# Spreading the closing products of the first query half over sixteen steps of attention

### What is the reference?

```python
x = x + linear_attention(layernorm(x))     # 16 heads of 64, no softmax
x = x + ffn(layernorm(x))                  # x @ weight.T + pooled @ disha
x = x + attention_b(layernorm(x))          # 16 heads of 16, rope, causal softmax:
#   ctx = softmax(mask(q @ k.T / 4)) @ v ;  return ctx @ wo_w + wo_b
x = x + ffn(layernorm(x))                  # the last layer
# x: (2, 2048, 256) float32
```

### What was edited?

The last block begins at step 80. Before, ctx, wo, turn and ffn of the first half stand at steps 81 to 84, and ctx, wo and turn of the second half at 85 to 87. After, the first half's stand at 73, 76, 77 and 81, and the second half's at 84, 86 and 88. The first of the two token tiles of wo is multiplied at step 74, and that of ffn at step 79, into the bank that their item has; the item itself then multiplies only the second tile. VectorE's work for an item stays one piece, after the second tile.

```diff
+CLOSING = {("ctx", 0): -7, ("wo", 0): -4, ("turn", 0): -3, ("ffn", 0): 1, ("ctx", 1): 4, ("wo", 1): 6, ("turn", 1): 8}
+
+FIRST_TILE = {FIRST_STEP[-1] - 6: ("wo", 0), FIRST_STEP[-1] - 1: ("ffn", 0)}
...
-    for i, what in enumerate(("ctx", "wo", "turn", "ffn")):
-        at[FIRST_STEP[-1] + 1 + i].append((what, 0))
-    for i, what in enumerate(("ctx", "wo", "turn")):
-        at[FIRST_STEP[-1] + BACK_LAG + 1 + i].append((what, 1))
+    for (what, half), behind in CLOSING.items():
+        at[FIRST_STEP[-1] + behind].append((what, half))
...
-                tiles = range(2 * half, 2 * half + 2)
+                tiles = range(2 * half + (item in FIRST_TILE.values()), 2 * half + 2)
...
+        def first_tile(item):
+
+            what, half = item
+            m = MAX_INDEX[item]
+            pe.wait_ge(mx_done, m)
+            if what == "wo":
+                token_major(2 * half, ring_bank(m), ctxT, wo)
+            else:
+                token_major(2 * half, ring_bank(m), x3T, weff)
...
             for item in BESIDE[s]:
                 bank_of_maxima(item)
+            if s in FIRST_TILE:
+                first_tile(FIRST_TILE[s])
             if s >= PV_LAG:
                 weigh(s - PV_LAG)
                 weigh(s - PV_LAG + 1)
             for item in BESIDE[s + 1]:
                 bank_of_maxima(item)
+            if s + 1 in FIRST_TILE:
+                first_tile(FIRST_TILE[s + 1])
```

### What did one profiled run look like?

One profiled execution on the slowest core, in us unless ns is written; L12 is line 12 of the kernel. 1 busy time (PEld: TensorE's weight loads), 2 busy tenths in 40 slices (PEclk: granted clock), 3 DMA queues, 4 the chain that ended last, 5 costly groups with the idle time before them and its releaser, 6 DMA issues.

```text
span 260.8 us, 6616 instructions; the slowest of 8 cores (258.0 to 260.8 us)
## 1 busy us (share of the span) xinstructions
PE 233.6 (90%) x2561; PEld 156.9 (60%) x2561; DVE 168.2 (64%) x433; ACT 133.0 (51%) x219; POOL 79.1 (30%) x104
## 2 busy tenths in 40 slices
PE   0999999999899997787899889999999999889964
PEld 0897588888577774644455455655555655556542
DVE  3631331879547996347899999979989977052134
ACT  3684130123663746722537443585677577734730
POOL 4001000000041557947898523362221212211200
PEclk9999999999999999799999999999999999999979
DMA  6999960000001927504513433000000000000011
GB/s 153 282 287 289 289 277 8 12 0 3 1 0 25 225 54 190 113 3 113 157 39 101 117 94 93 16 3 0 3 3 3 3 3 3 3 1 0 4 43 40
DMA packets 21121, 19.89 MB, mean 76 GB/s; under 512 B 8034, under 2 KB 20066, under 8 KB 20962
## 3 DMA queue, kind: packets, MB, share of 16 engines
q1 hardware_dynamic: 21018, 19.45, 27.2%
q10 hardware_dynamic: 72, 0.00, 0.0%
HBM read 10.37 MB, written 0.52 MB: 42 GB/s over the span
## 4 chain that ended last, share of the span: by engine, by line
PE 64%; DVE 21%; ACT 7%; issue 4%; DMA 1%; POOL 1%; POOLq 0%; DVEq 0%; ACTq 0%
PE ps L939 12%; PE ps L1065 11%; PE ps L1019 10%; DVE pm L773 9%; PE ps L1081 8%; PE ps L1091 5%; PE ps L921 4%; PE ps L1144 3%; PE ps L1105 3%; ACT region_p L642 2%; DVE region_p L738 2%; PE ps L992 1%; DVE ps L770 1%; DVE region_p L750 1%; PE ps L998 1%
## 5 line engine op out<-in xcount | busy, mean ns | idle before, releaser
L642 ACT ACTIVATE region_p<-ps 128x1024 f32<-128x1024 f32 (+3 forms) x96 | 69.2, 773 | 46.6 <-PE ps L1065 46.5
L773 DVE TENSOR_REDUCE pm<-ps 128x1 f32<-128x512 f32 (+2 forms) x128 | 76.2, 632 | 15.7 <-PE ps L1019 13.1
L1019 PE MATMUL ps<-region_k,qst 96*32 96x512 bf16 (+3 forms) x640 | 49.1, 353 | 8.3 <-DVE pm L773 6.7
L445 POOL TENSOR_TENSOR region_p<-region_p,seen 128x128 int32<-128x128 int32 x64 | 28.5, 455 | 77.2 <-ACT region_p L642 77.1
L1065 PE MATMUL ps<-qst,region_k 98*128 98x256 bf16 (+7 forms) x384 | 38.6, 242 | 1.4 <-ACT region_p L642 1.0
L1081 PE MATMUL ps<-region_p,vu 128*17 128x256 f32 (+7 forms) x768 | 38.4, 317 | 0.5 <-ACT region_p L642 0.4
L1065 PEld LDWEIGHTS ps<-qst,region_k 98*128 98x128 bf16 x384 | 29.2, 97 | 13.3 <-ACT region_p L642 6.4
L1019 PEld LDWEIGHTS ps<-region_k,qst 96*32 96x32 bf16 x640 | 14.3, 94 | 26.5 <-DVE pm L773 15.8
L1081 PEld LDWEIGHTS ps<-region_p,vu 128*17 128x17 f32 x768 | 20.0, 97 | 15.5 <-issue 1.6
L398 POOL TENSOR_TENSOR region_p<-region_p,region_r 128x1024 f32<-128x1024 f32 x4 | 9.4, 2360 | 44.6 <-ACT region_p L511 44.6
L939 PE MATMUL ps<-wqkvo,region_t 128*128 128x256 f32 x80 | 21.9, 419 | 0.1
(11 more groups left out here) (125 smaller groups left out, 285.3 us busy)
## 6 DMA issues: line engine op xcount, KB each, us to landing
region_k<-hml SPq DMA_DIRECT2D x24, 256.0 KB, 3.2
region_r<-in_rope SPq DMA_DIRECT2D x1, 2048.0 KB, 14.6
x<-in_x SPq DMA_DIRECT2D x3, 512.0 KB, 8.9
qst<-hml SPq DMA_DIRECT2D x24, 64.0 KB, 2.8
region_k<-in_wvT_a SPq DMA_DIRECT2D x1, 1024.0 KB, 14.2
region_k<-in_wkT_a SPq DMA_DIRECT2D x1, 1024.0 KB, 16.2
region_k<-in_woT_a SPq DMA_DIRECT2D x1, 1024.0 KB, 18.8
region_k<-in_wq_a SPq DMA_DIRECT2D x4, 256.0 KB, 9.1
```

Of the source, the lines that this page charges most:

```text
L445: pool.tensor_tensor(tile, tile, seen[:, :].unsqueeze(1).to_broadcast([P, HG, OT]), ALU.mult).then_inc(hid_ok, 1)
L642: act.activation(prob[:, s % SLOTS_P, :, off:], ps[:, bank:bank + 2, :].rearrange("p b (h t) -> p (b h) t", t=QB)[:, :, off:], ACT.Exp, sc ...
L773: dve.tensor_reduce(to, bank[:, 0:keys], AX.X, ALU.max).then_inc(mx_done, 1)
L1019: last = pe.matmul(ps[h * COLS:(h + 1) * COLS, bank, 0:keys], qst[0:KROWS, u * HG + h, (j * GT + a) * OT:(j * GT + a + 1) * OT], kst[0:KRO ...
```

### How long did it take before?

| What | Before |
|---|---|
| median of the runs | 262.6 us |
| profiled execution, its own time | 262.69 us |
| its span on the slowest core (core 7) | 260.8 us |
| TensorE matmul busy | 233.6 us (90%) |
| VectorE busy | 168.2 us (64%) |
| ScalarE busy | 133.0 us (51%) |
| GpSimd busy | 79.1 us (30%) |
| spans of the eight cores | 258.0 to 260.8 us |

### Did it help?

Change in run time: -0.74%.

The kernel takes 260.86 us (median of 12 runs), beside 262.63 us before (12 runs). The ratio is 0.9926, with a 95% interval of 0.9905 to 0.9947, so 1.4 to 2.5 us shorter. The time was forecast at 261.2 us. The ratio and its interval, like the counts of cores over all executions further down, leave out slow executions (over 1.5% above the kernel's fastest, or with one die over 1% longer at a lower clock), and the medians do not.

The account below looks back on a forecast made before the run. The prediction took TensorE, working in its own order, to bound the last two blocks: pairs 5.0 us longer, 6.8 us shorter, 0.4 us of small waits, so about 1.4 us gained. It forecast 261.2 us, range 260.0 to 262.5 us.

Parts of the forecast that it names:

- The sum of the pairs: Steps 72 to 88: some pairs 5.0 us longer, others 6.8 us shorter, 0.4 us of small waits, leaving about 1.4 us.
- Room of 0.28 us in each of the pairs 74, 76, 78 and 88: Pairs with no closing work before: the first 0.28 us of work put into each is free, beside the exponential's wait.
- The pair from step 78: In the last two blocks of attention, this pair of steps was to become 0.7 us longer.
- The wait behind the row transposes: Ahead of the context's transposes, behind block 7's row transposes: an added wait for VectorE's eviction, about 0.7 us.
- The first tile of the output projection: Pair 74: was to become 0.7 us longer, with half a product put at 0.99 us.
- The removed wait of 1.01 us: Among the crowded closing products: TensorE's wait of 1.01 us for VectorE was to be removed.
- The rival of the prediction: In the new chain, three VectorE waits of about 0.7 us eat the gain and more: 263.3 us; no separate chance given.
- The tail behind the last step stays as it is.: Behind the last attention step: the tail is unchanged, so all of the about 1.4 us gain lies on the path.

### Why was the prediction right, and which of its steps were not?

The main cause of the shorter time is the spread itself. TensorE takes the steps of attention in pairs, two scores and two weighings, with the closing items (context, output projection, transposes, last product) placed beside them. Before, seven of the eleven pairs of steps from 72 to 92 were quiet, without closing work. They took 1.72 to 1.81 us, which the exponential on ScalarE set: in the chain of waits, scores (0.62 us) and exponential (1.03 us) take turns there. The closing items crowded into pairs 82 to 86 (6.01, 4.15 and 3.27 us), all but the first half's context transposes. After, pairs 72 to 80 and 88 are 5.2 us longer in all and pairs 82 to 86 are 6.5 us shorter, so that the stretch takes 26.39 us in place of 27.68 us, on all eight cores alike. With the first half's products equally early but crowded into steps 73 to 76, and the second half's back at their old steps, the stretch took 28.20 us and the kernel 263.7 us; so it is the spreading that gains, not the earlier place. With the products whole at the new places it took 26.41 us and the kernel 260.97 us; so the splitting into tiles, on balance, gives nothing.

- **The sum of the pairs.** Forecast were 5.0 us longer, 6.8 us shorter and 0.4 us of small waits, about 1.4 us in all. Measured are 5.2 and 6.5 us, waits included, so 1.29 us. The mechanism held.
- **Room of 0.28 us in each of the pairs 74, 76, 78 and 88.** This held in sum and not one by one. Work and waits of 1.42, 1.66, 0.96 and 0.54 us were put there, from start to start, and the pairs grew by 1.24, 1.29, 0.44 and 0.32 us. So 0.18, 0.37, 0.52 and 0.22 us met room. The pair from step 78, put at 0.7 us longer, is the term that came out best.
- **The wait behind the row transposes.** It was put at 0.7 us and is 0.83 us. With the context's transposes one step later, behind the next scores, that wait was gone, and the stretch fell by a further 0.88 us, to 25.51 us.
- **The first tile of the output projection, put at 0.7 us for its pair.** This term was mis-sized: the pair from step 74 grew by 1.24 us. A 0.36 us wait for the context's eviction stands ahead of the tile, and the tile takes 1.06 us from its start to that of the weighing behind it, not 0.99 us.
- **The removed wait of 1.01 us.** It shrank to 0.15 us, but with the two new ones 1.34 us of waits for VectorE stand in the chain, against 1.23 us before. The rival of the prediction, that VectorE's evictions would eat the gain, was thus real, and smaller than the room that was filled: TensorE's idle time in the stretch fell from 2.53 to 1.79 us. The other 0.55 us of the gain is a fall of its modelled busy time, with the same instructions; how much of that is waiting that the model counts as work, no run here tells.
- **"The tail behind the last step stays as it is."** This step failed. The products behind the scores of step 94 did not change, but the granted clock did: in the profiled execution before, it fell to 1.2 GHz in the tail of all eight cores, which then took 13.79 to 14.96 us; after, three cores kept 2.4 GHz and took 12.88 to 12.95 us. The mean tail of the eight cores is 0.46 us shorter (14.43 to 13.97 us).

That the total agreed so well is in part luck. Errors of either sign cancelled in the sum of the pairs, and the time fell by 1.77 us (by the interval 1.4 to 2.5 us) where the stretch fell by 1.29 us. What makes up the remaining half microsecond is not settled.

The tail's clock is one candidate, but the slowest core sets the time, and the clock still fell on five of eight. Nor can it be all: over all executions, the cores whose mean clock read 1.00 from start to end took 257.3 us before (median of 9 of 232) and 255.6 us after (of 34 of 80), 1.7 us apart with no fall of the clock. The other candidate lies ahead of step 72, where nothing was changed. Before, three cores reached it only at 218.2 to 218.6 us. They are the three whose granted clock was 0.83 on the mean from 100 to 110 us of the span, and 1.00 on the five others. After, the latest core reached step 72 at 217.66 us, with a clock of 0.94 and 0.89 in the ten microseconds from 120 and from 130 us. An early fall to 0.83 also stands on three cores of the kernel with the context one step later and on one of that with the second half put back, so nothing shows that the change prevents it.

The Trainium skill, on the page "Perfetto Trace Analysis", section "Optimization Strategy", says that where the most contended engine changes over a kernel, mixing those regimes may help. The trace agrees: steps that waited for ScalarE and steps that filled TensorE were mixed, for 1.29 us.

The Trainium skill, on the same page, section "Matmuls", wants independent groups of matmuls to rotate through PSUM banks, so that one's eviction overlaps the next one's products. The trace shows what this kernel makes of it: the closing items rotate through three banks, but each waits by its semaphore until VectorE has finished the item before it, whether it reads that item's result or not, and the 0.83 us wait went only when other work, the scores, stood between.

### What carries over to other kernels?

Where a loop alternates between steps that wait for another engine and steps crowded with extra products, look at the length of each step and not at the engine's share: here, at 90% busy, seven pairs waited for the exponential, three others took 3.27 to 6.01 us, and four of the seven took in work and waits of 4.58 us for 3.29 us of length. Put a chain of products at intervals at which the other engine's eviction is hidden by work of the loop; a piece that must wait for the eviction right ahead of it pays in full (0.83 us here), however early it stands. Ask of each such wait whether it is for data: this one, and the 1.01 us before the change, were for items whose results the waiting transposes do not read. What a wait for the needed item alone would give was not run. Splitting gained 0.41 us for the product whose input was ready and lost 0.40 us for the one whose first tile waited 0.36 us.

### What did the runs show of the hardware that was not expected?

The granted clock behind the last step went with how steps 72 to 84 had been filled. In the profiled executions of the change and of the three kernels that also spread the first half's products, 15 of 32 cores kept 2.4 GHz through the last products (3, 3, 5 and 4 of 8). In the three kernels, the one before among them, that left two or more quiet pairs in a row between steps 72 and 84 none of 24 cores did, although the tail's own work was the same. Over all executions the difference is less sharp but stands: the mean clock of the whole execution, which an early fall lowers too, read 1.00 on 76 of 192 cores in the first four kernels, and on 23 of 392 in the other three.

Of these three, the one with the second half's transposes a step later had the four quiet pairs ahead of the end cut to three and still lost the clock on all eight cores of its profile; of the first four, the one with the second half put back had four quiet pairs there and kept it on four cores. A tail at full clock took 12.86 to 13.31 us, one in which it fell 13.76 to 15.27 us. That the filling of these steps is the cause is not shown, only that the two go together in seven kernels. Why the clock stays up on some cores and not on others of the same execution is open.
